# A recommendation tower on one NeuronCore: eleven tables looked up by one-hot products, gram in halves, identity transposes in TensorE's waits

## The chip, the core and the metric

The kernel runs on one NeuronCore of a Trainium2 chip, written directly in Bass: every engine has its own instruction list, and semaphores written by hand join them. The metric is the device time in microseconds (us) of one execution; lower is better.

## The reference

For each of 512 samples the kernel looks up one row of 128 numbers in each of 26 tables (8 with 1000 rows, 11 with 1250, 6 with 12500, one with 125000), puts the dense input of 128 numbers beside them, takes all dot products of different pairs of the 27 vectors, and sends these 351 numbers and the dense input through three layers:

```python
all_emb = jnp.concatenate([bottom_output[:, None, :], embeddings], axis=1)
gram = jnp.einsum('bfd,bgd->bfg', all_emb, all_emb)
z = gram[:, _TRIU_I, _TRIU_J]                      # 27 * 26 / 2 = 351
h = jnp.concatenate([z, r_bottom_output], axis=1)  # 479
h = jnp.maximum(h @ W_top1 + b_top1, 0.0)          # 512
h = jnp.maximum(h @ W_top2 + b_top2, 0.0)          # 256
y = h @ W_top3                                     # 1
```

## The kernel before, in words

**Two ways to a table row.** Twelve tables are looked up, fourteen are gathered. A lookup is a matrix product: a table lies in SBUF as 8 or 10 chunks of 128 rows, and for each chunk a one-hot matrix of 128 rows by 512 samples says which sample wants which row. The table is split in two parts, `high` (ScalarE, `split_high`, L487) and `low` (VectorE, `split_low`, L628), so that two products in the fast fp32r form give the row in full precision. Tables go in six groups of two (`GROUPS`, L28), with 8, 10, 8, 10, 8 and 8 chunks. VectorE makes most one-hot chunks (L624), both tables of a group at once (1024 wide); ScalarE makes the last of each group, two where a group has ten (`ACT_CHUNKS`, L36), each with two instructions, Abs (L507) and Relu (L510). The chunks stand in a ring of 8 buffers (`RING`), so making one waits for TensorE to have used the one eight before. For a chunk TensorE does two `high` products (L328) and two `low` ones (L333), 512 wide. When a group is done ScalarE copies its two PSUM banks into `featT` (`lookup_to_feat`, L513); groups take turns on the banks psH and psZ. The last group is multiplied in two halves of 256 samples (blocks 0 and 1, then 2 and 3). The ids that the one-hots are compared with are spread over all partitions by DMA (`ids_o`); those of group 0 are issued by ScalarE's queue at the very start (L560), all other loads by SyncE.

**The gathers.** GpSimd gathers the other tables with one indirect DMA for each table and block of 128 samples (L293), in blocks 0 to 3. They wait for `ids_g`, a small load at the head of SyncE's queue. TensorE transposes them in units of four tables (`transposes`, L344) into one of two PSUM banks psT in turn, and ScalarE or VectorE copies a unit to `featT` (`unit`, L522 and L637). A unit with number n waits for the copy of unit n-2. The dense input is transposed into psT[1] (L437) and copied by ScalarE in two instructions (L567, L568); the next unit in psT[1] waits for these (`bottomT_ready`).

**The blocks.** For each of the four blocks TensorE makes the gram: 128 samples, each a 27 by 27 product (L370), 64 of them into each of two banks. Profile rows of such a full fp32 product count it twice. ScalarE takes out the first half (L530), VectorE the second (L643); VectorE transposes the gram in three instructions (L651, L655, L657), ScalarE and VectorE pick the pairs (L536, L664, L665), TensorE transposes the pairs (L386), both copy them out, and then come layer 1 (L401, L407: 16 products), relu, layer 2 (L419: 8 products), relu, layer 3 (L427) and the copy of y (L558). The gram stands in eight pieces of 16 products (`gram_piece`): block 0's between chunks of the last lookup, blocks 1 to 3 between the products of layer 1 of the block before (`beside`). At the start TensorE does 24 transposes of the identity (`WARM`, L433) whose results nobody reads.

The order of the work on each engine is the order of the code; nothing else sorts it.

Of the kernel before, what the change touches and what calls it, by code (L numbers as in the profile page):

```python
# [15 lines left out]
P = 128  # L16
# [11 lines left out]
GROUPS = [SMALL[0:2], MEDIUM[0:2], SMALL[2:4], MEDIUM[2:4], SMALL[4:6], SMALL[6:8]]  # L28
# [7 lines left out]
ACT_CHUNKS = [1 if c == 8 else 2 for c in CHUNKS]  # L36
TABLE_AT = [sum(ROWS[f] for f in (ONEHOT + GATHERED)[:n]) for n in range(TABLES)]
GROUP_OF = [g for g, group in enumerate(GROUPS) for _ in group]

# [21 lines left out]
WARM = 24  # L61
PIECES = 8
# [3 lines left out]
AFTER = [[0], [1, 2], [3, 4], [5, 6], [7]]  # L66

def chunks_before(g):

    return sum(CHUNKS[:g])
# [40 lines left out]
def build(nc, ids_gather, ids_onehot, bottom, table_rows, w1_pairs, w1_bottom, b1, w2, b2, w3, out):  # L112
    with ExitStack() as ctx:
# [10 lines left out]
        ids_o = sb("ids_o", [P, len(GROUPS), WIDE * BATCH], I16)  # L124
# [77 lines left out]

        def lookup_bank(k, half=None):

            g = GROUP_OF[k] + (half or 0)
            return (psH if g % 2 == 0 else psZ)[k - len(sum(GROUPS[:GROUP_OF[k]], []))]
# [40 lines left out]
        def _(sp):  # L247
            def load_ids(g):
                sp.dma_start(ids_o[:, g, :], ids_onehot[g:g + 1, :].to_broadcast([P, WIDE * BATCH]))\
                    .then_inc(ids_o_in[g], 16)  # L250
# [16 lines left out]
            for g in range(2, NGR):  # L267
                load_ids(g)
                for n in range(len(GROUPS[g])):
                    load_table(len(sum(GROUPS[:g], [])) + n)  # L270
# [39 lines left out]
        def _(pe):  # L310
            def lookup(g, half=None, chunks=None):

                first = len(sum(GROUPS[:g], []))
# [22 lines left out]

            def units_out(n):
# [19 lines left out]
            def gram_piece(t, piece):  # L357

                h = piece * 2 // PIECES
                each = Q // PIECES  # L360
                if piece == 0:
                    units_out(NU * t + NU - 1)
                    pe.wait_ge(lookup_out, NGR if t < BLOCKS // 2 else NGR + 1)
                if t > 0 and piece % (PIECES // 2) == 0:
                    pe.wait_ge(gram_act if h == 0 else gram_dve, t)
                for i in range(piece * each, (piece + 1) * each):
                    n = i % HALF
                    for j in range(NQ):
                        sample = featT[:, t, i, j, 0:FEATS]
                        last = nc.tensor.matmul(psG[h][Q * j:Q * j + FEATS, n * FEATS:(n + 1) * FEATS],  # L370
                                                sample, sample, start=True, stop=True)
                if (piece + 1) % (PIECES // 2) == 0:
                    last.then_inc(gram_done, 1)
# [16 lines left out]
            def layer1(t, outs, beside=None):  # L390
# [3 lines left out]
                products = len(outs) * (ZCH + 1)  # L394
                at = 0
                for n in outs:
                    if n >= 2:
                        pe.wait_ge(h1_act if n == 2 else h1_dve, 2 * t + 1)
                    for c in range(-1, ZCH):
                        if c < 0:  # L400
                            last = nc.tensor.matmul(h1_psum(n), w1b_sb[:, n * P:(n + 1) * P], bottomT[:, bass.ts(t, P)],  # L401
                                                    start=True, stop=False)
                        else:
                            if n == 0 and c == 0:
                                pe.wait_ge(pairsT_act, t + 1)
                                pe.wait_ge(pairsT_dve, t + 1)
                            last = nc.tensor.matmul(h1_psum(n), w1p_sb[:, c, n * P:(n + 1) * P], pairsT[:, c, :],  # L407
                                                    start=False, stop=(c == ZCH - 1))
                        if c == ZCH - 1:
                            last.then_inc(h1_done, 1)  # L410
                        at += 1
                        if beside is not None and at * PIECES % products == 0:
                            gram_piece(beside, at * PIECES // products - 1)
# [18 lines left out]
            for n in range(WARM):  # L432
                nc.tensor.transpose(psT[0][:, n % 4, :], ident[:], ident[:])  # L433
# [5 lines left out]
            transposes(0, 0)  # L439
            lookup(1)  # L440
            transposes(0, 1)
            transposes(0, 2)
            lookup(2)
            transposes(0, 3)
# [329 lines left out]
```

## Time and profile before

| | us |
|---|---|
| median of 3 runs | 135.84 |
| lowest, highest of them | 135.13, 136.87 |
| the profiled execution, device time | 133.04 |
| its span, first to last instruction | 131.2 |
| TensorE busy | 111.3 |
| VectorE, ScalarE, GpSimd busy | 69.4, 60.7, 61.5 |
| mean granted TensorE clock | 0.96 of full |

PE is TensorE's products, PEld its weight loads, DVE VectorE, ACT ScalarE, POOL GpSimd, SP SyncE. A product's duration holds its way through the array, so several overlap, and the distance of two starts tells what one costs in a row. Busy time is no measure of what an engine could still take. The chain that ended last is the list of pieces of work that, followed back from the last instruction, each released the next.

### The profile page before, as it was taken

Reading aid. Unit: us, or ns where it says so; the run is one execution under the profiler, and the core shown is the slowest. Engines: PE = TensorE matmul, PEld = TensorE weight load, DVE = VectorE, ACT = ScalarE, POOL = GpSimd, SP = SyncE. Lnnn points to the kernel's source line nnn. Section 1 sums busy time; section 2 is a strip of 40 time slices with the busy share of each in tenths; the row PEclk is TensorE's granted clock in tenths of the full one; section 3 lists DMA queues with packets and bytes.
Section 4 is the critical chain, followed back from the end, with each engine's and each line's share of the span. In section 5 each row is a group of like instructions: output and inputs, shape, how many; then the busy total and the mean of one; then the engine's idle time right before and its main releaser. Section 6 shows DMA issues by size and latency. Waiting matters only on the chain.

```text
span 131.2 us, 3562 instructions
## 1 busy us (share of the span) xinstructions
PE 111.3 (85%) x1568; PEld 90.3 (69%) x1568; DVE 69.4 (53%) x104; ACT 60.7 (46%) x85; POOL 61.5 (47%) x64
## 2 busy tenths in 40 slices
PE   4838999987999999999798679985899878876793
PEld 4715788855868877879686558873788567664791
DVE  3299895794499696695000961085011952029221
ACT  3087307996996996978720421214111141202211
POOL 2488887887787788878778777000000000000000
PEclk9975799999999999999999999999779999999999
DMA  4999998358149993112122122000000000000000
GB/s 56 300 401 370 388 306 280 107 167 305 51 82 347 271 229 96 45 42 60 52 51 65 41 60 65 25 0 0 5 5 5 0 0 5 0 5 0 5 0 1
DMA packets 6541, 14.09 MB, mean 107 GB/s; under 512 B 1822, under 2 KB 2846, under 8 KB 6526
## 3 DMA queue, kind: packets, MB, share of 16 engines
q1 hardware_dynamic: 4590, 9.93, 23.1%
q0 software_dynamic: 1792, 3.67, 9.5%
q10 hardware_dynamic: 144, 0.26, 1.6%
q8 instruction: 12, 0.20, 0.6%
q14 instruction: 3, 0.02, 0.1%
HBM read 13.86 MB, written 0.00 MB: 106 GB/s over the span
## 4 chain that ended last, share of the span: by engine, by line
PE 52%; ACT 22%; DVE 14%; issue 7%; DMA 4%; DVEq 0%; ACTq 0%
PE psH L407 12%; PE psG L370 9%; PE psH L328 8%; PE psH L333 8%; ACT onehot L510 5%; ACT onehot L507 5%; DVE gramT L651 5%; ACT high L493 5%; ACT featT L518 4%; DMA ids_o<-ids_onehot 4%; PE psH L401 3%; PE psT L354 3%; ACT featT L524 3%; DVE onehot L624 2%; PE psZ L386 2%
## 5 line engine op out<-in xcount | busy, mean ns | idle before, releaser
L293 POOL DMA_INDIRECT emb<-table_rows,ids_g x56 | 60.7, 1084 | 20.0 <-issue 16.5
L624 DVE TENSOR_SCALAR onehot<-ids_o,row_of 128x1024 fp32r<-128x1024 int16 x44 | 30.8, 751 | 11.5 <-PE psH L333 4.7
L328 PE MATMUL psH<-onehot,high 128*128 128x512 f32 (+1 forms) x64 | 20.6, 402 | 3.0 <-ACT high L493 2.6
L333 PE MATMUL psH<-onehot,low 128*128 128x512 f32 (+1 forms) x64 | 19.6, 386 | 0.6 <-DVE low L633 0.6
L407 PE MATMUL psH<-pairsT,w1p_sb 117*128 117x128 f32 x96 | 17.8, 302 | 1.7 <-DVE pairsT L671 1.7
L328 PE MATMUL psZ<-onehot,high 128*128 128x512 f32 (+1 forms) x56 | 16.3, 371 | 2.6 <-ACT onehot L510 2.6
L678 DVE TENSOR_SCALAR h1T<-psH,b_sb 128x128 f32<-128x128 f32 x8 | 2.8, 351 | 27.7 <-PE psH L407 27.7
L370 PE MATMUL psG<-featT 128*27 128x27 f32 x1024 | 14.5, 193 | 2.2 <-issue 2.1
L328 PEld LDWEIGHTS psH<-onehot,high 128*128 128x128 f32 x64 | 11.8, 199 | 6.4 <-DVE onehot L624 2.3
L633 DVE TENSOR_TENSOR low<-table,high 128x1024 fp32r<-128x1024 f32 (+1 forms) x12 | 15.2, 1306 | 1.6 <-ACT high L493 1.5
L493 ACT ACTIVATE high<-table 128x1024 fp32r<-128x1024 f32 (+1 forms) x12 | 13.1, 1140 | 5.7 <-DMA table<-table_rows 5.7
L333 PE MATMUL psZ<-onehot,low 128*128 128x512 f32 (+1 forms) x56 | 15.6, 359 | 0.0
L407 PEld LDWEIGHTS psH<-pairsT,w1p_sb 117*128 117x128 f32 x96 | 13.5, 198 | 2.9 <-ACT pairsT L542 1.2
L370 PEld LDWEIGHTS psG<-featT 128*27 128x27 f32 x1024 | 11.0, 107 | 6.4 <-issue 3.3
L333 PEld LDWEIGHTS psH<-onehot,low 128*128 128x128 f32 x64 | 12.2, 200 | 3.7 <-DVE low L633 1.6
L328 PEld LDWEIGHTS psZ<-onehot,high 128*128 128x128 f32 x56 | 9.6, 189 | 5.2 <-ACT onehot L510 4.1
L333 PEld LDWEIGHTS psZ<-onehot,low 128*128 128x128 f32 x56 | 10.0, 189 | 1.6
L518 ACT ACTIVATE featT<-psH 128x512 f32<-128x512 f32 (+1 forms) x8 | 7.3, 1037 | 6.7 <-PE psH L333 6.7
L548 ACT ACTIVATE h1T<-psH,b_sb 128x128 f32<-128x128 f32 x8 | 2.9, 367 | 15.1 <-PE psH L407 15.1
L507 ACT ACTIVATE onehot<-ids_o,minus_row 128x1024 fp32r<-128x1024 int16 x8 | 9.2, 1154 | 0.0
L354 PE MATMUL psT<-ident,emb 128*128 128x128 f32 x56 | 8.0, 275 | 1.3 <-ACT featT L524 1.3
L643 DVE COPY gram<-psG 128x432 f32<-128x432 f32 x4 | 2.4, 607 | 12.6 <-PE psG L370 12.6
(44 smaller groups left out, 106.0 us busy)
## 6 DMA issues: line engine op xcount, KB each, us to landing
table<-table_rows SPq DMA_DIRECT2D x8, 512.0 KB, 5.2
table<-table_rows SPq DMA_DIRECT2D x4, 640.0 KB, 7.0
ids_o<-ids_onehot SPq DMA_DIRECT2D x5, 256.0 KB, 6.4
emb<-table_rows,ids_g POOLq DMA_INDIRECT x56, 3.1
w1p_sb<-w_pairs SPq DMA_DIRECT2D x1, 702.0 KB
w_sb<-w SPq DMA_DIRECT2D x1, 512.0 KB
ids_o<-ids_onehot ACTq DMA_DIRECT2D x1, 256.0 KB, 4.8
bottom_sb<-bottom SPq DMA_DIRECT2D x1, 256.0 KB, 8.1
```

Of the source, the lines that this page charges most:

```text
L293: nc.gpsimd.indirect_dma_start(out=emb[:, slot, :], out_offset=None, in_=table_rows[:], in_offset=bass.IndirectOffsetOnAxis(ap=ids_g[:, t ...
L328: nc.tensor.matmul(lookup_bank(k, half)[:, n0:n1], high[k % SPLIT][:, c, :], ring[:, k - first, n0:n1], start=(c == 0), stop=False)
L333: last = nc.tensor.matmul(lookup_bank(k, half)[:, n0:n1], low[k % SPLIT][:, c, :], ring[:, k - first, n0:n1], start=False, stop=(c == CHUN ...
L354: last = nc.tensor.transpose(psT[n % 2][:, m, :], emb[:, slot, :], ident[:])
L370: last = nc.tensor.matmul(psG[h][Q * j:Q * j + FEATS, n * FEATS:(n + 1) * FEATS], sample, sample, start=True, stop=True)
L407: last = nc.tensor.matmul(h1_psum(n), w1p_sb[:, c, n * P:(n + 1) * P], pairsT[:, c, :], start=False, stop=(c == ZCH - 1))
L493: nc.scalar.activation(high[k % SPLIT][:, 0:CHUNKS[g], :], table[k % RAW][:, 0:CHUNKS[g], :], ACT.Copy)\
L507: nc.scalar.activation(chunk, ids_o[:, g, :], ACT.Abs, bias=minus_row[:, which, c:c + 1]).then_inc(distance_ready, 1)
L510: nc.scalar.activation(chunk, chunk.bitcast(F32), ACT.Relu, scale=-1.0, bias=1.0)\
L518: last = nc.scalar.activation(dense_to(k, t0, t1), by_block(lookup_bank(k, half)[:, t0 * P:t1 * P]), ACT.Copy)
L624: nc.vector.tensor_scalar(onehot[at % RING][:].rearrange("p w b -> p (w b)"), ids_o[:, g, :], row_of[:, which, c:c + 1], None, ALU.is_equal)\
L633: nc.vector.tensor_tensor(low[k % SPLIT][:, 0:n, :], table[k % RAW][:, 0:n, :], high[k % SPLIT][:, 0:n, :].bitcast(F32), ALU.subtract)\
```

## The change

- **Tables.** Group 3 keeps one of its two tables, so eleven are looked up and fifteen gathered; there are 60 gathers instead of 56, and the last unit of a block has three tables instead of two. Group 3's one-hots are 512 wide.
- **ScalarE's chunks.** ScalarE makes one chunk in every group (`ACT_CHUNKS`), VectorE the rest. In the last group ScalarE makes its chunk before it copies group 4's banks; before, after.
- **Start.** ScalarE waits for `ids_g` before it issues the load of group 0's ids, so that this load and ScalarE's work behind it start later. The identity is transposed 35 times instead of 24.
- **Units.** Two units instead of one stand between lookups 0 and 1, and one instead of two after later ones (`AFTER`); units (2,1) to (3,3) go to other places.
- **Gram.** It goes in two halves of 64 products. Block 0's halves stand between chunks 2|3 and 5|6 of the last lookup, block 1's right behind it with a unit ahead of each, block 2's within layer 1 of block 1, block 3's alone after layer 3 of block 2. Layer 1 is not mixed with gram pieces any more.
- **Identity transposes.** 12 stand ahead of unit (3,3) and 32 ahead of the pair transposes of block 3 (`keep_warm`).
- VectorE and ScalarE have their copies in the order that this needs. The helper `FIRST` and the layout of `ids_o` follow from the odd number of tables.

```diff
-GROUPS = [SMALL[0:2], MEDIUM[0:2], SMALL[2:4], MEDIUM[2:4], SMALL[4:6], SMALL[6:8]]
+GROUPS = [SMALL[0:2], MEDIUM[0:2], SMALL[2:4], MEDIUM[2:3], SMALL[4:6], SMALL[6:8]]
...
-ACT_CHUNKS = [1 if c == 8 else 2 for c in CHUNKS]
+ACT_CHUNKS = [1 for c in CHUNKS]
...
-WARM = 24
-PIECES = 8
+WARM = 35
...
-AFTER = [[0], [1, 2], [3, 4], [5, 6], [7]]
+AFTER = [[0, 1], [2, 3], [4], [5], [6]]
...
+            def keep_warm(bank, count):
+
+                for n in range(count):
+                    nc.tensor.transpose(bank[:, 0, :], ident[:], ident[:])
...
-            def gram_piece(t, piece):
-
-                h = piece * 2 // PIECES
-                each = Q // PIECES
-                if piece == 0:
+            def gram_half_products(t, h):
+
+                if h == 0:
                     units_out(NU * t + NU - 1)
                     pe.wait_ge(lookup_out, NGR if t < BLOCKS // 2 else NGR + 1)
-                if t > 0 and piece % (PIECES // 2) == 0:
+                if t > 0:
                     pe.wait_ge(gram_act if h == 0 else gram_dve, t)
-                for i in range(piece * each, (piece + 1) * each):
-                    n = i % HALF
+                for n in range(HALF):
...
+            for g in range(1, NGR):
+                for n in AFTER[g - 1]:
+                    transposes(n // NU, n % NU)
+                lookup(g, 0 if g == NGR - 1 else None)
             transposes(1, 3)
-            lookup(5, 0)
+            pe.wait_ge(pad_ready, 1)
+            lookup(5, 1, range(0, 3))
+            gram_half_products(0, 0)
+            lookup(5, 1, range(3, 6))
+            gram_half_products(0, 1)
+            lookup(5, 1, range(6, 8))
             transposes(2, 0)
...
+            gram_half_products(1, 0)
             transposes(2, 1)
-            transposes(2, 2)
-            transposes(2, 3)
+            gram_half_products(1, 1)
             pair_transposes(0)
...
+            units_out(3 * NU + 1)
+            keep_warm(psT[1], 12)
+            transposes(3, 3)
+            gram_half_products(3, 0)
+            gram_half_products(3, 1)
+            keep_warm(psT[0], 32)
             pair_transposes(3)
...
-            act.dma_start(ids_o[:, 0, :], ids_onehot[0:1, :].to_broadcast([P, WIDE * BATCH])).then_inc(ids_o_in[0], 16)
+            act.wait_ge(ids_g_in, 16)
+            act.dma_start(ids_of(ids_o, 0), ids_of(ids_onehot, 0).to_broadcast([P, WIDE * BATCH]))\
+                .then_inc(ids_o_in[0], 16)
...
             for g in range(1, NGR):
+                if g == NGR - 1:
+                    encode(g)
                 lookup_to_feat(g - 1)
```

**Where instructions moved, first place: TensorE between lookup 0 and lookup 1, before.** psT1 holds the transposed dense input after the first row, and psT0 the first gathered unit.

```order
L333 MATMUL psH1<-onehot7,low1 128x512
L437 MATMUL psT1<-ident,bottom_sb 128x128 x4
L354 MATMUL psT0<-ident,emb 128x128 x4
L328 MATMUL psZ0<-onehot0,high2 128x512
L328 MATMUL psZ1<-onehot0,high3 128x512
L333 MATMUL psZ0<-onehot0,low2 128x512
```

The same place now:

```order
L340 MATMUL psH1<-onehot7,low1 128x512
L436 MATMUL psT1<-ident,bottom_sb 128x128 x4
L366 MATMUL psT0<-ident,emb 128x128 x4
L366 MATMUL psT1<-ident,emb 128x128 x4
L335 MATMUL psZ0<-onehot0,high2 128x512
L335 MATMUL psZ1<-onehot0,high3 128x512
```

A second unit, which writes psT1, now stands ahead of lookup 1.

**Second place: ScalarE in group 3, before**, from the copy of group 2's banks (psH0, psH1) to its last one-hot for group 3.

```order
L518 ACTIVATE featT<-psH0 128x4x4x32
L518 ACTIVATE featT<-psH1 128x4x4x32
L524 ACTIVATE featT<-psT1 128x128x2
L524 ACTIVATE featT<-psT0 128x128x4
L493 ACTIVATE high0<-table0 128x1024
L493 ACTIVATE high1<-table1 128x1024
L507 ACTIVATE onehot2<-ids_o,minus_row 128x1024
L510 ACTIVATE onehot2<-onehot2 128x1024
L507 ACTIVATE onehot3<-ids_o,minus_row 128x1024
L510 ACTIVATE onehot3<-onehot3 128x1024
```

And now:

```order
L519 ACTIVATE featT<-psH0 128x4x4x32
L519 ACTIVATE featT<-psH1 128x4x4x32
L525 ACTIVATE featT<-psT0 128x128x4
L494 ACTIVATE high3<-table3 128x1024
L494 ACTIVATE high0<-table0 128x1024
L508 ACTIVATE onehot3<-ids_o,minus_row 128x512
L511 ACTIVATE onehot3<-onehot3 128x512
```

One unit and one one-hot chunk fewer stand there, and the one that stays is half as wide.

**Third place: TensorE from layer 1 of block 2 to the pair transposes of block 3, before** (the start of it; pieces of block 3's gram take turns with products of layer 1 seven times more).

```order
L354 MATMUL psT<-ident,emb 128x128 x2
L401 MATMUL psH<-bottomT,w1b_sb 128x128
L370 MATMUL psG<-featT 27x27 x16
L407 MATMUL psH<-pairsT,w1p_sb 128x128
L370 MATMUL psG<-featT 27x27 x16
```

And now, from the end of layer 1:

```order
L411 MATMUL psH<-pairsT,w1p_sb 128x128 x3
L366 MATMUL psT<-ident,emb 128x128 x4
L419 MATMUL psZ<-h1T,w_sb 128x128 x8
L427 MATMUL psH<-h2T,w_sb 1x128 x2
L347 MATMUL psT<-ident 128x128 x12
L366 MATMUL psT<-ident,emb 128x128 x3
L379 MATMUL psG<-featT 27x27 x128
L347 MATMUL psT<-ident 128x128 x32
L394 MATMUL psZ<-ident,pairs 117x128 x3
```

The whole gram of block 3 stands behind layer 3 of block 2, with identity transposes ahead of the unit that it needs and behind it.

## Rows read from the trace of the kernel before

**Rows 1.** The page: busy time by engine, and the gathers' group.
```profile
PE 111.3 (85%) x1568; PEld 90.3 (69%) x1568; DVE 69.4 (53%) x104; ACT 60.7 (46%) x85; POOL 61.5 (47%) x64
...
L293 POOL DMA_INDIRECT emb<-table_rows,ids_g x56 | 60.7, 1084 | 20.0 <-issue 16.5
```

**Rows 2.** Timeline of 0 to 9 us: start, length, engine, line, [idle before].
```profile
0.74 0.40 ACTq L560 DMA_DIRECT2D ids_o<-ids_onehot  x1
...
1.71 4.29 PE L433 MATMUL psT<-ident 128*128 128x128 f32 x24 [1.71 <-POOL ident L287]
...
4.85 1.10 POOL L293 DMA_INDIRECT emb<-table_rows,ids_g  x1 [3.20 <-DMA ids_g<-ids_gather]
...
5.62 3.46 DVE L624 TENSOR_SCALAR onehot<-ids_o,row_of 128x1024 fp32r<-128x1024 int16 x5 [3.15 <-DMA ids_o<-ids_onehot]
...
8.04 0.68 PE L328 MATMUL psH<-onehot,high 128*128 128x512 f32 x1 [2.05 <-ACT high L493]
```

**Rows 3.** DMA queues in 1.5 to 2.5 us: packets, MB, share of 16 engines.
```profile
q10 hardware_dynamic: 43, 0.09, 58.7%
q1 hardware_dynamic: 109, 0.02, 14.5%
```

**Rows 4.** Chain that ended last, 17 to 35 us: start, length, what.
```profile
17.18 0.45 PE psH L328 x2
...
19.90 0.44 PE psT L437 x4
...
21.77 2.08 ACT featT L518 x2
...
24.44 1.85 ACT high L493 x2
26.29 1.04 ACT onehot L507
...
33.62 1.37 ACT featT L524 x2
```

**Rows 5.** Windows: stretch, length, PE, PEld, DVE, ACT, POOL busy (starts), PEclk, DMA share, GB/s.
```profile
19.51:64.47 44.96, 41.97 (x210) 33.98 (x209) 32.03 (x40) 38.11 (x42) 35.20 (x33) 1.00 0.52 156
66.43:72.24 5.81, 5.32 (x270) 4.53 (x269) 0.00 (x0) 0.53 (x1) 4.59 (x5) 1.00 0.24 61
77.89:85.99 8.10, 8.01 (x287) 6.64 (x287) 0.70 (x2) 1.27 (x3) 3.48 (x4) 1.00 0.16 45
88.00:92.30 4.30, 2.13 (x14) 1.24 (x14) 2.66 (x7) 1.68 (x5) 0.00 (x0) 1.00 0.00 0
93.00:97.20 4.20, 4.20 (x104) 3.49 (x92) 0.00 (x0) 0.37 (x1) 0.00 (x0) 0.59 0.03 8
...
123.10:126.68 3.58, 3.58 (x32) 3.58 (x33) 0.35 (x1) 0.73 (x2) 0.00 (x0) 1.00 0.02 5
```

**Rows 6.** Chain that ended last, from 72 us to the end.
```profile
72.97 1.91 DVE gramT L651
...
75.88 0.46 ACT pairs L536
...
78.35 0.35 PE psG L370 x32
...
92.29 0.46 PE psH L407 x2
...
107.62 0.91 PE psH L407 x6
...
126.68 1.58 PE psZ L419 x14
...
129.40 0.27 ACT y_sb L558
```

**Rows 7.** L433 alone in 1.7 to 4.6 us: duration ns min/median/max.
```profile
L433 PE MATMUL psT<-ident x14: 367/421/473, 1.7 to 4.5; 128*128 128x128 f32 x14
```

**Rows 8.** The same line in 4.9 to 6.2 us.
```profile
L433 PE MATMUL psT<-ident x10: 272/273/273, 4.7 to 5.7; 128*128 128x128 f32 x10
```

More of the change, by code:

```diff
@@ L35 @@
 MOST = max(CHUNKS)
-ACT_CHUNKS = [1 if c == 8 else 2 for c in CHUNKS]
+ACT_CHUNKS = [1 for c in CHUNKS]
 TABLE_AT = [sum(ROWS[f] for f in (ONEHOT + GATHERED)[:n]) for n in range(TABLES)]
 GROUP_OF = [g for g, group in enumerate(GROUPS) for _ in group]
+FIRST = [sum(len(group) for group in GROUPS[:g]) for g in range(len(GROUPS))]
 ORDER = [0] + [1 + f for f in ONEHOT] + [1 + f for f in GATHERED]
@@ L398, in layer1 @@
                         pe.wait_ge(h1_act if n == 2 else h1_dve, 2 * t + 1)
[L399 to L413, printed above, removed]
+                    nc.tensor.matmul(h1_psum(n), w1b_sb[:, n * P:(n + 1) * P], bottomT[:, bass.ts(t, P)],
+                                     start=True, stop=False)
+                    if n == 0:
+                        pe.wait_ge(pairsT_act, t + 1)
+                        pe.wait_ge(pairsT_dve, t + 1)
+                    for c in range(ZCH):
+                        last = nc.tensor.matmul(h1_psum(n), w1p_sb[:, c, n * P:(n + 1) * P], pairsT[:, c, :],
+                                                start=False, stop=(c == ZCH - 1))
+                    last.then_inc(h1_done, 1)
             def layer2(t):
@@ L431, in _ @@
             pe.wait_ge(ident_ready, 1)
-            for n in range(WARM):
-                nc.tensor.transpose(psT[0][:, n % 4, :], ident[:], ident[:])
+            keep_warm(psT[0], WARM)
             lookup(0)
@@ L465, in _ @@
+            transposes(2, 2)
             layer2(0)
             layer3(0)
+            pair_transposes(1)
+            layer1(1, range(0, 1))
+            transposes(2, 3)
+            layer1(1, range(1, 2))
+            gram_half_products(2, 0)
+            layer1(1, range(2, 4))
+            gram_half_products(2, 1)
+            layer2(1)
             transposes(3, 0)
-            pair_transposes(1)
-            layer1(1, range(0, N1), beside=2)
-            layer2(1)
             layer3(1)
@@ L472, in _ @@
             transposes(3, 1)
+            pair_transposes(2)
+            layer1(2, range(0, N1))
             transposes(3, 2)
-            pair_transposes(2)
-            layer1(2, range(0, 2))
-            transposes(3, 3)
-            layer1(2, range(2, 4), beside=3)
             layer2(2)
             layer3(2)
+            units_out(3 * NU + 1)
[4 more added lines that the diff above has]
+            keep_warm(psT[0], 32)
@@ L596, in _ @@
             relu1(1, 2)
+            unit(3, 0)
             relu2(1)
@@ L599, in _ @@
             pick_pairs(2)
-            unit(3, 2)
             pairsT_to_sbuf(2)
```

92 lines of the change are left out of this document (39 added, 53 removed).

## The prediction

> **What bounds the kernel now.** The page comes first: TensorE is busy 111.3 of 131.2 us, and no other engine comes near [rows 1]. The chain that ended last then shows that TensorE isn't alone. Up to 64 us it is fed by a chain on ScalarE: copy of two banks, unit, two `high` splits, one-hot [rows 4]. After that each block goes once through gram, VectorE's transposes, the pick, three layers [rows 6]. The windows tell what each stretch holds [rows 5]. Three stretches follow.
>
> *Start.* VectorE waits until 5.62 for group 0's ids. TensorE has ended its identity transposes at 6.0, idles 2.05 us and then starts lookup 0 [rows 2].
>
> *Lookups 1 to 5, first half, 19.51 to 64.47.* These take 45.0 us [rows 5]. A chunk costs two pairs of 0.45, so 0.90, four transposes cost 0.44 [rows 4]. 36 chunks make 32.4, 8 half-wide ones 3.6, 32 transposes 3.5: 39.5. Some ten handovers at 0.1 to 0.2, seen as the longer first pair behind a wait, are 1.3 (estimate); 4.2 us are TensorE waiting for ScalarE's chunks.
>
> *Blocks.* The first product of layer 1 on pairs starts at 77.89, 92.29, 107.62 and 123.10 [rows 5, 6]: 14.4, 15.3 and 15.5 us for blocks 0 to 2, and 8.1 from there to the end.
>
> **The change part by part, against the profiled execution (133.04, span 131.2).**
>
> *Start.* ScalarE's ids now wait for `ids_g`. Today these two transfers run side by side: GpSimd is released at 4.85 [rows 2], but 109 small packets, with shares of 14.5%, are through by 2.5 us, while the ids' queue holds 58.7% [rows 3]. So `ids_g` waits today for stragglers behind the ids. Alone it should be there at about 3.0 (estimate; at the latest 4.6, 0.2 before GpSimd's start). The ids took from 0.74 to 5.6, 4.9 us; issued at 3.0 to 3.2, and against table packets instead of `ids_g`, with the same 4.9 and 0.2 more they come at about 8.2. VectorE starts 2.7 us later. Bounds: if they come in 4.0 us, +1.5; if `ids_g` lands as today, +4.0. This is on the path: VectorE's first chunks and both `low` splits precede TensorE's stream. Eleven more identity transposes at 0.11 lead to 7.2 and lie in a wait; nobody is queued behind them who could start. The gathers start some 1.5 us earlier.
>
> *One unit more ahead of lookup 1.* It writes psT1, which ScalarE empties last thing before its copy of lookup 0's banks at 21.77 [rows 4]; counting 0.2 by which its operations overlap that is 22.0, 2.5 us after lookup 0's end at 19.51. TensorE has 0.9 us of transposes to do there, so a new wait of 1.6 us. Behind it stands lookup 1. ScalarE's queue (copy, units, splits) is no later for it. Bounds 1.3 to 1.8.
>
> *One table fewer.* 20 products of 0.225: -4.5. Its gathers (four more, 1.38 us each by 60.7 + 16.5 over 56 [rows 1]) end near 87 us, and block 3's last unit is asked for after 100, so GpSimd stays off the path; three more transposes by 64 us are +0.3.
>
> *One chunk of ScalarE a group.* A chunk is twice 1.05 on ScalarE [rows 4]. In group 1 ScalarE needs 2.08 (banks) + 1.4 (two units, as at 33.62) + 2.0 (two splits with a gap) + 2.1 = 7.6 behind the copy of the dense input [rows 4]; TensorE, with 0.5 of transposes, comes to the last chunk after 0.5 + 9 x 0.90 = 8.6: no wait. In group 2 it is 6.8 against 7.1, in group 4 5.9 against 6.7, and in group 5 the chunk is made first, 2.1 against 3.6. All 4.2 us of today's waits go. VectorE makes one more wide chunk in group 1, and nine half-wide ones instead of eight wide ones in group 3; it has 32.0 of 45.0 us busy [rows 5] and hides that. What is late next is group 3, now only 10 x 0.45 = 4.5 us long: ScalarE needs 2.08 (banks), 0.7 (unit), 2.0 (splits) and the half-wide one-hot. That one lies between half, 1.05, and a whole, 2.1; I take 1.45, since a fixed part doesn't halve. Sum with a handover 6.3, against 0.44 + 9 x 0.45 = 4.5 on TensorE: a new wait of 1.9 (1.4 to 2.6).
>
> Together: -4.5 - 4.2 + 1.6 + 1.9 + 0.3 = -4.9, with the start -2.2. The first half of the last lookup ends near 62.3 instead of 64.47.
>
> *To block 0's pairs.* TensorE has 11 transposes (1.2), 8 half chunks (3.6) and now both blocks' gram: 32 rows of products cost 0.35 [rows 6], so a half (128 rows) 1.4 and four 5.6. Sum 10.4. The wait for ScalarE's copies ahead of the first half is 0.2. The rest is handovers and bubbles: the stretch 66.43 to 72.24 holds 2.8 of gram and 1.35 of chunks in 5.81 us, 1.65 over, and TensorE is busy only 5.32 of it though it waits for no engine [rows 5]. I take 1.8 for twice the gram with as many changes (0.8 to 3.3). Pair transposes start at 74.7, the first pair product at 76.2, as pick to product is 2.0 today (75.88 to 77.89), 1.5 of it behind the pick. VectorE's take and transposes of block 0 lie beside block 1's gram. Shift at this mark: -1.7.
>
> *Block 0.* Today layer 1 and gram take 8.1 in turns [rows 5]; alone they are 3.58 [rows 5] and 2.8, so taking turns costs 1.7. Now: layer 1 3.7, unit 0.44, layer 2 1.7, relu to y 1.4 (128.26 to 129.67) [rows 6], pick to product 2.0: 9.25 against 14.4. VectorE's transposes of block 1's gram (1.9) lie beside layer 1 and cost it 0.15. Shift -6.85.
>
> *Block 1.* Layer 1 3.6, unit 0.33, gram 2.8, handovers and bubbles 0.7 (0.3 to 1.2), layer 2 1.7; then unit (3,0) with its copy stands in ScalarE's queue ahead of the relu, 0.44 + 0.7; 1.4; 2.0. Sum 13.7 against 15.3. In the old 15.3 are 1.3 us of lower clock: 93.0 to 97.2 has a granted clock of 0.59 and 104 rows, which at the pace of 77.89 to 85.99 (287 in 8.1) take 2.9 [rows 5]. Shift -8.5.
>
> *Block 2.* Here gram leaves the shadow. Layer 1 3.6, unit 0.44, layer 2 1.7, relu and layer 3 1.1, 12 identity transposes 1.3, unit with copy 1.1, gram 2.8 with 1.0 over (0.2 to 2.0), take 0.7 (72.24 to 72.97), transposes 2.35 (2.9 less the unit copied within), pick to product 2.0. Sum 18.1 against 15.5: +2.6. The 32 identity transposes, 3.5, have the same length as take, transposes and pick and lie beside them; without that cover they would be on the path in full. The 12 aren't hidden: the unit's gathers are long in.
>
> Shift at the end -5.9; the tail of 8.1 stays. Span 125.3, device time 127.1. The median of the runs lies 2.8 above the profiled execution; I subtract the shift from it: 135.84 - 5.9 = **129.9 us**.
>
> **A rule against the identity transposes.** The profile first: in the first 24 of them the duration falls from 421 to 273 ns [rows 7, 8] with nothing but transposes before; the column of the granted clock says 1.00 throughout, but these are durations of 1.2 and 2.4 GHz. The Trainium skill, "TensorE: Matmul & The Clock Gate", Part 4 (PE-mode transpose), says that the full clock doesn't engage for transposes, since they don't count as busy in the same way. By that rule the 32 would leave layer 1 of block 3 at half clock; by this trace they hold it. The trace decides, and the rule's outcome is a rival.
>
> **Rivals.**
>
> *A. The gram runs dense.* If bubbles belong to today's mixing alone, 2.3 us of the 3.5 that I added in three places go, and with ids at +1.5 the shift is -9.4: 126.4. For it: between 77.89 and 85.99 TensorE shows 8.01 busy and no bubble. Against it: there slower products stood between the pieces. Chance 0.18.
>
> *B. New waits eat the gain.* Ids at +4.0, group 3's wait at 2.6, bubbles at their upper ends (+1.5, +0.5, +1.0): +5.0, 134.9, no difference. For it: dense gram is what bubbles stand in. Chance 0.14.
>
> *C. The clock falls in the gaps, slower.* After block 0 and after block 1 TensorE has short work and long waits for relu, pick and copy: some 4 us with about 2 of work. Such a gap, 88.00 to 92.30 with 2.13 busy, came right before today's fall [rows 5]; the ones ahead of blocks 0 and 3 brought none: the granted clock is 1.00 in the windows behind them [rows 5]. A fall costs 1.3 in 4.2 us. To be slower by over 2% it must eat 8.6, so the lower level must hold for some 28 us, from block 0 to the pairs of block 3: then 138.6. Chance 0.06.
>
> *D. The identity transposes don't hold the clock.* Work takes 4.2 for 2.9 us at a mean clock of 0.59 [rows 5], 1.45 times as long, some 1.6 at the lower level itself (estimate). Gram 3 and layers 1 and 2 of the last block are 8.1 us at most, so up to +4.9, of which I take 3.4, since the clock comes back within: 133.3. Chance 0.05; against it stand [rows 7, 8].
>
> **How the numbers follow.** My forecast has 0.57 (its own range 127 to 133). What a measurement of this kernel can tell from no change is 2%, 2.7 us: faster ends at 133.1. The forecast and A give faster nearly whole, with 0.77; B, D and the forecast's edge give no difference 0.17; C gives slower 0.06. The range from 125.8 to 134.6 takes in A and most of B.
>
> **What would show it.** First one-hot on VectorE at 8.3 instead of 5.62; a wait of 1.6 at unit (0,1) for ScalarE; no wait for ScalarE's chunk but in group 3, 1.9 there; first pair products at 76.2, 85.4, 99.1 and 117.2. Wrong it is if the ids come before 7, if gram halves take 1.4 or 2.0 instead of 1.6 to 1.8, or if a granted clock of 0.5 shows behind 60 us.

## The result, and the profile after

| us | median | lowest, highest | runs |
|---|---|---|---|
| changed kernel | 130.52 | 129.53, 132.91 | 5 |
| kernel before, beside it | 135.13 | 134.14, 136.87 | 5 |

The ratio is 0.968 (95% interval 0.960 to 0.976): 4.4 us less, faster (the medians of all runs differ by 4.6). Two repeats beside the experiments gave 0.981 (0.969 to 0.993) and 0.964 (0.953 to 0.974). The profiled execution of the changed kernel took 132.91 us with a span of 131.1, hardly less than the 133.04 of the one before: it was one of the slow ones of its kernel, that one one of the quick ones. So the profiles say where time is spent, and the timed runs how much was won.

Each execution's time goes with its mean granted clock. Executions of the two kernels with the same clock, here and beside the experiments, compare like this (median us, number):

| mean granted clock | 0.90 | 0.925 | 0.936 | 0.948 | 0.96 | 0.973 |
|---|---|---|---|---|---|---|
| before | 140.5 (10) | 137.8 (11) | 137.1 (2) | 135.5 (9) | 135.0 (6) | 132.9 (1) |
| changed | none | none | 132.7 (4) | 131.5 (4) | 130.8 (9) | 129.1 (1) |

The six of the kernel before at 0.96 leave out its profiled execution, 133.04 at the same clock. At equal clock the change is worth 3.7 to 4.4 us. The rest of a comparison is how often the clock fell, and that may be the kernel's doing too: 21 of these 39 executions of the kernel before are at 0.925 or lower, none of the 18 of the changed one.

**The page** (busy us and instructions; the gathers; the instruction queue):

```profile
PE 108.3 (83%) x1607; PEld 93.7 (71%) x1607; DVE 67.9 (52%) x105; ACT 52.8 (40%) x79; POOL 64.3 (49%) x68
...
q8 instruction: 12, 0.20, 0.6%
...
L300 POOL DMA_INDIRECT emb<-table_rows,ids_g x60 | 63.5, 1058 | 19.3 <-issue 18.0
```

ScalarE is 7.9 us less busy than in [rows 1], TensorE only 3.0.

**Timeline of the start** (answers to [rows 2]; start, length, engine, line, [idle before]):

```profile
1.71 6.34 PE L347 MATMUL psT<-ident 128*128 128x128 f32 x35 [1.71 <-POOL ident L294]
...
2.67 0.37 ACTq L562 DMA_DIRECT2D ids_o<-ids_onehot  x1
...
2.92 1.10 POOL L300 DMA_INDIRECT emb<-table_rows,ids_g  x1 [1.27 <-DMA ids_g<-ids_gather]
...
10.51 2.19 DVE L630 TENSOR_SCALAR onehot<-ids_o,row_of 128x1024 fp32r<-128x1024 int16 x3 [8.04 <-DMA ids_o<-ids_onehot]
...
11.37 0.73 PE L335 MATMUL psH<-onehot,high 128*128 128x512 f32 x2 [3.32 <-DVE onehot L630]
```

`ids_g` is there by 2.67, a little ahead of the forecast 3.0, and GpSimd starts 1.9 us earlier. But the ids of group 0, issued at 2.67, take 7.7 us and not 4.9: VectorE's first one-hot starts at 10.51, 4.9 later than in [rows 2]. The queues (packets, MB, share of 16 engines) tell why. First the stretch 2.5 to 6 us, then 6 to 7 and 7 to 9:

```profile
q1 hardware_dynamic: 323, 1.09, 92.6%
...
q1 hardware_dynamic: 55, 0.11, 81.8%
q10 hardware_dynamic: 7, 0.01, 3.7%
...
q1 hardware_dynamic: 132, 0.52, 70.3%
q10 hardware_dynamic: 105, 0.20, 26.4%
```

q1 is SyncE's queue with the tables, q10 ScalarE's with the ids. Until 6 us q10 moves nothing. In the kernel before it had most of the start [rows 3].

**Timeline of the lookups**, the only two waits of TensorE from lookup 1 to the first half of the last:

```profile
27.05 0.66 PE L366 MATMUL psT<-ident,emb 128*128 128x128 f32 x4 [1.18 <-ACT featT L571]
...
50.61 0.50 PE L335 MATMUL psZ<-onehot,high 128*128 128x512 f32 x1 [1.19 <-ACT onehot L511]
```

These are the two new waits of the forecast, 1.2 us each. In the kernel before the same stretch has five waits for ScalarE's wide one-hots, 0.41, 0.94, 0.40, 0.29 and 0.94 us, 2.98 together; all five are gone.

**Chain that ended last, from 72 us** (answers to [rows 6]; start, length, what):

```profile
72.60 0.77 issue
...
75.54 1.67 issue
77.20 1.15 PE psG L379 x63
...
79.88 1.62 PE psH L411 x6
...
90.96 0.91 PE psH L411 x6
...
104.02 0.91 PE psH L411 x6
...
112.51 0.70 issue
113.20 2.07 PE psG L379 x125
115.28 1.91 issue
117.18 0.51 PE psG L379 x31
...
122.93 0.91 PE psH L411 x6
```

The four L411 rows are the first pair products of blocks 0 to 3. "issue" within a row of gram products is TensorE standing still with nothing to wait for: 0.77, 1.67 and 1.91 us here, and 0.37 in block 2's gram at 97.00. Only the 0.70 at 112.51 has another cause, the unit that VectorE copies. With them block 1's two gram halves take 2.6 and 3.3 us, block 3's two together 4.5; block 0's take 1.7 each.

**Windows** (answers to [rows 5]; stretch, length, PE, PEld, DVE, ACT, POOL busy, PEclk, DMA share, GB/s):

```profile
24.61:63.35 38.74, 36.37 (x191) 30.52 (x190) 29.51 (x41) 29.66 (x35) 30.31 (x27) 1.00 0.50 155
...
79.88:90.96 11.08, 9.61 (x60) 8.87 (x60) 4.99 (x10) 2.58 (x7) 3.62 (x4) 0.77 0.12 31
...
78.00:85.00 7.00, 6.82 (x63) 6.50 (x54) 4.11 (x6) 1.12 (x4) 4.89 (x6) 0.51 0.21 52
```

Lookups 1 to 5 now take 38.7 instead of 45.0 us. Behind the standstill at 75.54 the granted clock is 0.51, the lower level, for 7 us.

### The profile page after: what moved, and what is told of

It is laid out like the page before. It is cut to its first block, busy times and chain, and to the rows that moved or that the text cites. A ratio compares the mean times of both kernels' runs of the same rounds, so it can differ in the third digit from the quotient of the medians.

```text
span 131.1 us, 3637 instructions
## 1 busy us (share of the span) xinstructions
PE 108.3 (83%) x1607; PEld 93.7 (71%) x1607; DVE 67.9 (52%) x105; ACT 52.8 (40%) x79; POOL 64.3 (49%) x68
## 4 chain that ended last, share of the span: by engine, by line
PE 70%; DVE 8%; DMA 7%; issue 7%; ACT 7%; DVEq 0%; ACTq 0%
PE psH L340 11%; PE psH L335 10%; PE psH L411 10%; PE psG L379 9%; DMA ids_o<-ids_onehot 6%; PE psZ L335 6%; PE psZ L340 6%; PE psZ L419 5%; PE psT L366 5%; PE psH L405 3%; DVE onehot L630 2%; PE psZ L394 2%; PE psH L427 2%; DVE low L639 2%; DMA ids_g<-ids_gather 1%
## 5 line engine op out<-in xcount | busy, mean ns | idle before, releaser
L300 POOL DMA_INDIRECT emb<-table_rows,ids_g x60 | 63.5, 1058 | 19.3 <-issue 18.0
L630 DVE TENSOR_SCALAR onehot<-ids_o,row_of 128x1024 fp32r<-128x1024 int16 (+1 forms) x46 | 30.1, 706 | 14.4 <-DMA ids_o<-ids_onehot 8.0
L411 PE MATMUL psH<-pairsT,w1p_sb 117*128 117x128 f32 x96 | 15.6, 306 | 1.5 <-DVE pairsT L677 1.5
L379 PE MATMUL psG<-featT 128*27 128x27 f32 x1024 | 12.3, 193 | 5.5 <-issue 5.4
L411 PEld LDWEIGHTS psH<-pairsT,w1p_sb 117*128 117x128 f32 x96 | 13.9, 218 | 2.3 <-ACT pairsT L543 1.2
L335 PE MATMUL psZ<-onehot,high 128*128 128x512 f32 (+1 forms) x46 | 13.7, 360 | 1.2 <-ACT onehot L511 1.2
L340 PE MATMUL psZ<-onehot,low 128*128 128x512 f32 (+1 forms) x46 | 13.3, 353 | 0.0
L347 PE MATMUL psT<-ident 128*128 128x128 f32 x79 | 11.6, 316 | 1.7 <-POOL ident L294 1.7
L347 PEld LDWEIGHTS psT<-ident 128*128 128x128 f32 x79 | 10.9, 166 | 2.0 <-POOL ident L294 1.7
L335 PEld LDWEIGHTS psZ<-onehot,high 128*128 128x128 f32 x46 | 8.0, 189 | 2.6 <-ACT onehot L511 1.6
L525 ACT ACTIVATE featT<-psT 128x512 f32<-128x512 f32 (+1 forms) x12 | 7.1, 613 | 6.6 <-PE psT L366 6.6
```

Of the source, the lines that this page charges most:

```text
L300: nc.gpsimd.indirect_dma_start(out=emb[:, slot, :], out_offset=None, in_=table_rows[:], in_offset=bass.IndirectOffsetOnAxis(ap=ids_g[:, t ...
L335: nc.tensor.matmul(lookup_bank(k, half)[:, n0:n1], high[k % SPLIT][:, c, :], ring[:, k - first, n0:n1], start=(c == 0), stop=False)
L340: last = nc.tensor.matmul(lookup_bank(k, half)[:, n0:n1], low[k % SPLIT][:, c, :], ring[:, k - first, n0:n1], start=False, stop=(c == CHUN ...
L347: nc.tensor.transpose(bank[:, 0, :], ident[:], ident[:])
L525: nc.scalar.activation(unit_to(t, u), unit_from(t, u), ACT.Copy).then_inc(feat_act, 1)
L630: nc.vector.tensor_scalar(chunk_of(g, c), ids_of(ids_o, g), row_of[:, which, c:c + 1], None, ALU.is_equal)\
```

## The experiments

Ratios are to the kernel before, run beside each.

**1. The changed kernel again**, with four others on one chip.

> The changed kernel once more, for a second profile. Theory 1 (the clock fell at random in the first profile): span 127.5 to 129, the granted clock is 1.00 behind block 0's gram, the first one-hot of VectorE again at 10.5 us and idle stretches marked issue again stand within the gram of blocks 0, 1 and 3, 4 to 6 us in all. Theory 2 (the fall belongs to the change, because of the stalls in block 1's gram): the clock is at 0.5 for some 6 us behind it again and the span is 131.

131.20 us (7 runs), ratio 0.981 (0.969 to 0.993). First pair products at 79.2, 89.4, 102.4, 122.6; the clock fell at 79 to 83 and again at 116 to 120. The marks repeat within 1.6 us.

**2. Ids at once.**

```diff
-            act.wait_ge(ids_g_in, 16)
```

> The changed kernel without ScalarE's wait for ids_g ahead of its ids load. Theory 1 (the late ids delay the whole kernel one for one): first one-hot at 5.6 instead of 10.5, all marks up to block 0's pairs 4.5 to 5 us earlier, time about 125.5, 4 to 5 us below the changed kernel. Theory 2 (the wait pays for itself, since gathers start 1.9 us earlier and the TensorE wait is filled with identity transposes): within 1 us of the changed kernel.

125.93 us (6), ratio 0.939 (0.924 to 0.953), 5.3 less than the changed kernel beside it. The timeline:

```profile
6.40 3.41 DVE L629 TENSOR_SCALAR onehot<-ids_o,row_of 128x1024 fp32r<-128x1024 int16 x5 [3.92 <-DMA ids_o<-ids_onehot]
```

4.1 us come at the first one-hot (10.51 less 6.40), and the first gram comes 4.9 us earlier than in experiment 1 (60.41 against 65.30). So the later load is on the path in full. At equal clock the gain is 3.2 to 3.7 us (127.1 at 0.959, 125.9 at 0.973); the rest goes with a clock that fell less. The wait costs about as much as the whole change wins.

**3. No identity transposes** but the 35 at the start.

```diff
-            keep_warm(psT[1], 12)
...
-            keep_warm(psT[0], 32)
```

> The changed kernel without the 12 and the 32 identity transposes around block 3's gram (their results are read by nobody). Theory 1 (they hold the clock): the 12 gone gives 1.3 us back, but the clock falls at block 3's layers and takes 2 to 3: slower by 1 to 2 us than the changed kernel. Theory 2 (the clock holds without them): faster by 1.3 us, clock 1.00 at the end.

130.45 us (6), ratio 0.980 (0.965 to 0.995), 0.75 less than experiment 1, within the spread. The windows show what they hold off:

```profile
114.00:116.00 2.00, 0.00 (x0) 0.00 (x0) 1.87 (x3) 0.00 (x0) 0.00 (x0) 0.62 0.00 0
116.00:118.00 2.00, 0.94 (x4) 0.93 (x5) 1.35 (x5) 0.72 (x2) 0.00 (x0) 0.50 0.00 0
```

TensorE stands still, the clock falls, and the last part (first pair product of block 3 to the end) takes 9.3 instead of 8.2 us. Without the 12 the gram comes earlier, yet its standstill grows to 2.66. What is saved and what is lost are about the same. At equal clock this kernel is the shorter one by 1.3 us at 0.947 (130.2 against 131.5) and 2.2 at 0.934 (130.45 against 132.7), but its clocks are 0.921 to 0.947 where experiment 1 has 0.935 to 0.961. So each theory has a part: the transposes cost time and give back clock.

**4. Twelve tables looked up again.**

```diff
-GROUPS = [SMALL[0:2], MEDIUM[0:2], SMALL[2:4], MEDIUM[2:3], SMALL[4:6], SMALL[6:8]]
+GROUPS = [SMALL[0:2], MEDIUM[0:2], SMALL[2:4], MEDIUM[2:4], SMALL[4:6], SMALL[6:8]]
```

> The changed kernel with twelve tables looked up and fourteen gathered again. Theory 1 (TensorE and ScalarE bind): 20 products more, 4.5 us, and the wait of 3.1 us for ScalarE in group 3 goes: slower by 1.5 to 2.5 us. Theory 2 (TensorE alone binds): slower by 4.5 us less 0.3 for the transposes. Theory 3 (the gathers bound it): not slower at all.

134.50 us (13), ratio 1.005 (0.996 to 1.013): 3.3 more than experiment 1. At the first gram it is 4.0 later. The table is 4.5 of products, less the 1.2 us wait that its going brings in group 3, and with it ScalarE is late by 0.40 once more: 3.7. The 3.3 lie between the first two theories; the third is out.

**5. Small products that need nobody**, to ask whether TensorE can run dry of instructions: 160 products of the gram's form, of the identity, ahead of lookup 0. The one wait for the identity lies before them.

```diff
+            for n in range(160):
+                nc.tensor.matmul(psT[0][0:FEATS, 0, 0:FEATS], ident[:, 0:FEATS], ident[:, 0:FEATS], start=True, stop=True)
```

> The changed kernel with 160 more products of 27 by 27 (320 rows, 640 instructions with their weight loads) between the identity transposes and lookup 0, where TensorE waits for one-hots anyway; they read only the identity, write only a psT bank that nobody reads then, and wait for nothing. 
138.25 us in one run. Timeline, then the window behind:

```profile
8.13 5.35 PE L434 MATMUL psT<-ident 128*27 128x27 f32 x188
15.42 5.19 PE L434 MATMUL psT<-ident 128*27 128x27 f32 x132 [1.95 <-issue]
```

```profile
15.42:20.50 5.08, 5.08 (x132) 5.08 (x131) 2.70 (x4) 0.12 (x1) 3.86 (x5) 0.66 0.64 220
```

In the middle of identical products, with no operand or semaphore to come, TensorE idles 1.95 us, and the clock is lower behind it. The pace was not the expected one: 28 ns a row where the gram takes 9 to 11, which may be because all of these write one place. There was one gap, not several. So theory 2 is out, since these products have no operands to wait for, and theory 1 holds in kind. The page of this kernel has 15 packets on the instruction queue instead of 12, three more for 640 more instructions. The first of them comes at 12.9 us, just ahead of this gap.

That queue ties it up. 12 packets bring 0.20 MB, 16 KB each. TensorE has 1607 products and 1607 weight loads, so if nearly all are its own, a packet holds some 260 of them: 128 rows of gram with their weight loads, which run in 1.4 us dense. In the changed kernel's profile no packet comes from 113 to 114.5; from 114.5 to 116 there is one (packets, MB, share):

```profile
q8 instruction: 1, 0.02, 4.3%
```

It comes near 114.8, and the gap ends at 117.2. The gap stands behind 222 rows, not at a half's end (128), where the semaphores are. No two packets of q8 in this profile are closer than about 3.4 us.

Where the gap stands can be checked over the other kernels, since each edit shifts block 3's gram in TensorE's list of instructions. One row is one product with its weight load:

| kernel | rows ahead of block 3's gram, against the changed kernel | rows of the gram ahead of its gap |
|---|---|---|
| changed, five profiles (also 2 and 8) | same | 222 |
| without the identity transposes (3) | 12 fewer | 234 |
| twelve tables looked up (4) | 20 more, 4 fewer | 206 |
| 160 small products (5) | 320 more | 158 |

```profile
112.99 0.36 PE L379 MATMUL psG<-featT 128*27 128x27 f32 x22 [2.66 <-issue]
...
119.87 0.67 PE L379 MATMUL psG<-featT 128*27 128x27 f32 x50 [2.61 <-issue]
...
122.02 1.01 PE L379 MATMUL psG<-featT 128*27 128x27 f32 x98 [1.91 <-issue]
```

These are experiments 3, 4 and 5; the 22, 50 and 98 rows behind the gap leave 234, 206 and 158 of 256 ahead of it. The first two shifts come out exactly: 222 + 12 and 222 - 16. The third does with two steps of 128: 222 - 320 + 256. Within block 1 the two gaps of the changed kernel are 127 rows apart (78, 4 transposes, 45). So the gaps stand at fixed places of the list, which lie about 128 rows apart, one packet's worth, or a multiple of that, whatever the products there read, write or wait for. That is shown. That the packets' pace then sets the length of a gap is still inferred; nothing here changes the pace itself.

**6. Block 3's gram within layer 1 of block 2**, in halves, its units before it, no 12 and no 32. ScalarE's and VectorE's copies go in the order that this needs.

```diff
-            layer1(2, range(0, N1))
+            layer1(2, range(0, 1))
             transposes(3, 2)
...
+            layer1(2, range(1, 2))
+            transposes(3, 3)
+            layer1(2, range(2, 3))
+            gram_half_products(3, 0)
+            layer1(2, range(3, 4))
+            gram_half_products(3, 1)
```

> The changed kernel with block 3's gram in two halves within layer 1 of block 2, as block 2's is within block 1's, units (3,2) and (3,3) ahead of it, and without the 12 and 32 identity transposes. Theory 1 (instruction supply plus an exposed gram): the idle 1.9 to 2.2 us in it fall to 0.5 or less, layer 1, 2 and 3 of block 2 cover VectorE's transposes, block 2 takes 13 to 13.5 us instead of 18.9 to 20.2: 5.5 to 6.5 us faster than the changed kernel, about 124.5. Theory 2 (supply binds wherever the gram stands): the idle moves along, only the 1.3 us of the 12 and some of the exposed gram come back: 2 to 3 us faster.

130.15 us (6), 0.9 less than the changed kernel on the same chip (12). From its chain:

```profile
106.68 1.04 issue
...
109.28 1.89 issue
...
116.83 1.62 PE psH L411 x6
```

Block 2 takes 15.8 (101.04 to 116.83) instead of 18.9, but the standstills stay, and the clock then falls, so that the last part takes 11.2 instead of 8.2. Three are won and three lost in this profile, at a clock of 0.933. At 0.958 the kernel took 126.75 (1 run), 4.0 less than the changed one at that clock, and at 0.946 129.86, 1.6 less. Theory 2 is right that the standstills move along; the time is not what either said.

**7. Experiments 2 and 6 together.**

> The kernel of e_gram3_inside, and ScalarE's wait for ids_g taken out. Theory 1 (the two gains lie in different places and add): 5 us of the start and 6 of block 2: 119.5 to 120.5. Theory 2 (a fall of the clock takes part of it): 121 to 123.

124.92 us (6), ratio 0.918 (0.908 to 0.928): above both theories. It is 6.2 less than the changed kernel (12), where the two edits alone gave 5.3 and 0.9, so they add, but experiment 6 had not given its six.

**8. A later second unit.**

```diff
-AFTER = [[0, 1], [2, 3], [4], [5], [6]]
+AFTER = [[0], [1, 2], [3], [4, 5], [6]]
```

> The changed kernel with the order of units behind the lookups as before at the first place: unit (0,1) stands behind lookup 1, so that lookup 1 doesn't wait for ScalarE to empty psT1. Theory 1 (that wait of 1.2 us is on the path): lookup 1 starts 1.2 to 1.6 us earlier and the time falls by about 1.2, unless ScalarE's chunk of group 1 is then late. Theory 2 (ScalarE's chunk takes the wait's place): no difference.

129.82 us (6), ratio 0.944 (0.931 to 0.957). The wait of 1.18 ahead of lookup 1 is gone, nothing takes its place, and the first gram comes 1.9 us earlier (63.30 against 65.18). The gram gives some back: its largest gap is 1.75 in block 1 and 2.46 in block 3. The time falls by 1.3 against the changed kernel (12), but at equal clock by 0.5 or less (130.3 against 130.8 at 0.96, 131.7 against 131.5 at 0.947). So the wait is on the path up to the gram; what is left of it at the end is not shown.

**9. The front of the change with the rear of before**: start, eleven tables, ScalarE's chunks and units as changed; gram in pieces of 16 within layer 1 and no later identity transposes, as before, and the later copies in the order of before.

```diff
-            gram_half_products(1, 0)
-            transposes(2, 1)
-            gram_half_products(1, 1)
...
-            layer1(0, range(0, N1))
+            layer1(0, range(0, N1), beside=1)
...
+            layer1(1, range(0, N1), beside=2)
...
+            layer1(2, range(2, 4), beside=3)
```

> The changed kernel with the front of the change (start, eleven tables, one chunk of ScalarE, units, up to the first half of the last lookup) and the rear of the kernel before (gram in eight pieces of 16, blocks 1 to 3 of it within layer 1, no identity transposes behind the start). Theory 1: front and rear both gain, as in my sum (front -2.2, rear -3.7): this run lies 3 to 4 us above the changed kernel and 1 to 2 below the kernel before. Theory 2: the rear gains nothing, since the profiled rears were 67.8 (changed) and 66.7 us (before) long, and all that the change won is the front's: then it is as fast as the changed kernel or up to 1 us faster, and the difference to before is -3 to -4.5.

133.78 us (6), ratio 0.983 (0.977 to 0.988), 2.7 more than the changed kernel beside it (131.09). At a clock of 0.96 and 0.948 it took 132.4 and 133.1, where before takes 135.0 and 135.5. So the front is worth 2.3 to 2.6 us, the rear 1.6: theory 1 holds in kind, the rear's part is smaller than the 3.7 of the sum. The timeline has the first pair products:

```profile
77.60 0.46 PE L420 MATMUL psH<-pairsT,w1p_sb 117*128 117x128 f32 x2 [0.39 <-DVE pairsT L680]
...
91.81 0.46 PE L420 MATMUL psH<-pairsT,w1p_sb 117*128 117x128 f32 x2 [0.46 <-DVE pairsT L680]
```

Blocks 0 and 1 take 14.2 and 14.9 us here, and the largest standstill in a gram is 0.78 (0.74 in the kernel before, 1.02 in experiment 10).

**10. One ScalarE chunk a group in the kernel before**, nothing else.

```diff
-ACT_CHUNKS = [1 if c == 8 else 2 for c in CHUNKS]
+ACT_CHUNKS = [1 for c in CHUNKS]
```

> The kernel before with one ScalarE chunk in every group, nothing else. Theory 1: the 4.2 us in which TensorE waited for ScalarE in lookups 1 to 5 go nearly whole, since nothing else is late there: -3 to -4.2 us. Theory 2: with wide chunks VectorE or the ring of eight buffers takes the place of ScalarE, or the rear gives the time back: 0 to -1.5 us.

134.98 us (6), ratio 0.994 (0.985 to 1.003), which is inconclusive by itself. The waits that are left in its lookups:

```profile
37.97 0.73 PE L328 MATMUL psH<-onehot,high 128*128 128x512 f32 x2 [0.43 <-ACT onehot L510]
...
61.88 0.39 PE L328 MATMUL psZ<-onehot,high 128*128 128x256 f32 x1 [0.93 <-ACT onehot L510]
```

The first gram comes at 64.43 instead of 66.43: 2.0 us, not 4.2. Of the 2.98 us of waits, 1.36 are left. ScalarE still makes group 5's chunk behind group 4's banks here, and two wide units and splits stand ahead of group 2's. In the changed kernel these two go as well: `encode` stands ahead of the banks in group 5, and ahead of group 2's chunk one table is split, not two. At equal clock the edit is worth 1.3 to 2.3 us (136.5, 134.9, 133.1 at 0.925, 0.936, 0.948), but none of its runs is above 0.948, where four of eleven of before beside it are; in the profiled one the last part takes 9.7 us instead of 8.1. So the size lies between the theories, and the rest of the 4.2 is not this edit's.

**11. The best of it**: experiments 2, 6 and 8 together.

> The changed kernel with three edits together: group 0's ids issued at once (alone -5.3 against the changed kernel), units after lookups as [0], [1, 2], [3], [4, 5], [6] (alone -1.4 to -2 at the first gram), block 3's gram in layer 1 of block 2 (alone -0.5 to -1). Theory 1: the gains lie in different stretches and add: -7 to -8 against the changed kernel, 123 to 124 us, ratio to before 0.90 to 0.91. Theory 2: they don't all add, because the supply of instructions and the clock behind it take back what the gram gains: as fast as the first and the third together, 0.915 to 0.925.

121.65 us (6), ratio 0.898 (0.893 to 0.902). It beats the changed kernel by 9.4 us and theory 1 by one; at a clock of 0.97 it took 121.7 (2 runs) where the changed one took 129.1 (1), at 0.946 125.4 (1) against 131.5 (4). So at equal clock the gains add to 6 to 7.5, and the rest is a clock that fell less. Its chain:

```profile
71.00 0.91 PE psH L411 x6
...
79.89 0.91 PE psH L411 x6
...
93.99 0.91 PE psH L411 x6
...
102.23 1.89 issue
...
109.78 1.62 PE psH L411 x6
```

With the clock at 1.00 in it, block 0 takes 8.9 us. The gaps in gram remain.

**12. The changed kernel once more**, beside 9 to 11.

> The changed kernel itself beside these three, so that they can be compared with it on one chip. Both theories: ratio to before 0.965 to 0.985, the clock at its lower level behind 76 us in some stretch of the profile, first pair products near 79.5, 90, 103 and 122.5.

131.09 us (6), ratio 0.964 (0.953 to 0.974). Timeline around the 32 identity transposes, then the windows:

```profile
112.07 2.07 PE L379 MATMUL psG<-featT 128*27 128x27 f32 x222 [0.69 <-issue]
116.05 0.43 PE L379 MATMUL psG<-featT 128*27 128x27 f32 x34 [1.91 <-issue]
116.41 5.38 PE L347 MATMUL psT<-ident 128*128 128x128 f32 x32
121.62 0.49 PE L394 MATMUL psZ<-ident,pairs 128*117 128x128 f32 x3
```

```profile
117.00:119.00 2.00, 2.00 (x13) 2.00 (x12) 1.86 (x2) 0.00 (x0) 0.00 (x0) 0.56 0.03 8
119.00:121.00 2.00, 2.00 (x13) 2.00 (x12) 1.57 (x5) 0.45 (x1) 0.00 (x0) 0.58 0.00 0
121.00:123.00 2.00, 1.55 (x15) 1.39 (x14) 0.42 (x1) 0.28 (x1) 0.00 (x0) 1.00 0.00 0
```

Behind the gap of 1.91 the clock falls while the transposes run: it is granted in full from 116.4 to 117, at 0.50 from 117.5 to 120.5, and in full again from 121, all with transposes alone. They take 5.4 us instead of 3.7 and end at 121.79, 1.1 us after the pick (120.68): now they are themselves on the path. The same gap of 1.91 in the first profile brought no fall, the granted clock is 1.00 behind it; why it comes in one and not in the other stays open.

## Why the prediction was right, and where its steps were not

The forecast of 129.9 us stands 0.6 from the median, and its kind, faster, held. The sum was -5.9 us, the measured difference -4.4 (-4.6 by medians). Several of its terms missed, in both directions, and two of the three signs that I had named for being wrong came: gram halves of 2.6 and 3.3 us where 2.0 was the limit, and a granted clock of 0.5 behind 60 us. So the total is right with steps that are not.

| first pair product of block | 0 | 1 | 2 | 3 |
|---|---|---|---|---|
| predicted | 76.2 | 85.4 | 99.1 | 117.2 |
| profile after | 79.9 | 91.0 | 104.0 | 122.9 |
| ids at once (2) | 74.4 | 84.0 | 97.0 | 117.1 |

- **Start**: forecast +2.7, bounds +1.5 to +4.0; measured +4.9 at the first one-hot, outside the bounds. `ids_g` landed at 2.65, forecast 3.0. The step that failed is "with the same 4.9 and 0.2 more": behind started table packets ScalarE's queue got nothing until 6 us (that the tables' packets held it up is read from the order in time; no run here moves them). It is the largest miss. Without the added wait (2), the marks are 0.6 to 2.6 us behind the forecast's less its 2.7.
- **Unit ahead of lookup 1**: forecast a wait of 1.6, measured 1.18; its whole removal (8) gave 1.9 at the first gram.
- **Lookups**: -4.9 forecast from one end of the stretch to the other, -6.2 measured (38.7 against 45.0). The wait in group 3 is 1.2 in the timeline, and the group takes 6.0 instead of the 4.5 of its products, so 1.5 against 1.9 forecast. The table itself, 4.5 of products, is borne out by 4. The 4.2 us of waits were what was left of the 45.0 less products and handovers; the timeline marks 2.98. They went, but one chunk a group alone takes 1.6 of them and 2.0 us of time (10); the narrower group and the earlier last chunk take the rest.
- **To block 0's pairs**: 13.9 forecast, 16.5 measured. I had allowed 1.8 for bubbles and handovers; 0.77 and 1.67 us are two standstills alone. What is over the work comes to 4.4 and not 1.8, outside the 0.8 to 3.3 that I gave; the last 2 us of it are also at the lower clock.
- **Block 0**: 9.25 forecast, 11.1 measured, since the clock was at 0.51 from 78 to 85 us. With the clock full it is 8.9 (11), so the parts were right. The forecast had no fall of the clock there; C had one, with 0.06.
- **Block 1**: 13.7 and 13.1. **Block 2**: 18.1 and 18.9 (20.2 and 19.9 in the repeats); the standstill of 1.9 is at the upper end of what I gave (2.0). **Tail**: 8.1 and 8.2.
- **The 32 identity transposes**: "lie beside" held in the first profile (3.7 us) and not in the repeats (5.4 in both). The reason to expect cover was right and the cover too thin: when the clock falls they last longer than what they hide behind. Leaving them out costs as much as it saves (3).
- **Rivals**: A is out, dense gram has more standstill, not less. B had part of the truth (start and bubbles), yet the lookups gave more than I had. Of C the falls occurred, several times, but each for 3 to 7 us and not 28, and in the changed kernel's three profiles behind standstills in the gram, not in the waits for relu, pick and copy that C named. Of D a part occurred: in both repeats the clock falls within the 32 transposes, behind the gap in the gram, so they don't keep it up there; but it comes back while they run. The Trainium skill, "TensorE: Matmul & The Clock Gate", Part 4 (PE-mode transpose), says that full clock doesn't engage for transposes. The windows of experiment 12 speak against it: with transposes alone from 116.4 to 121.6, the granted clock goes from 0.56 and 0.58 to 1.00.

So the time came out near the forecast by luck as much as by the sum, because misses cancelled: the lookups gave 1.3 more than my sum and cover some of the start's 2.2 and of the standstills. By medians the shift was 1.3 too large, and before's median beside this run was 0.7 below the one that I started from, which leaves 0.6.

What stays open: at the first gram the profile of experiment 9 is where the one of before is (66.42, 66.43), yet its timed runs are 2.4 us shorter at equal clock. The profiled execution of before, with 133.04, is 2 us below the six others at its clock. I have no profile of a usual one and can't say in which stretch these 2 us lie. That the packets' pace sets the length of the gaps also stays an inference; their place is shown (5). And nothing here shows what decides whether the clock falls behind a standstill.

## What to carry to other kernels

Price a load that is put behind another by when its queue gets its first packets, not by its old length: here a wait that freed one small load cost 5.3 us by medians (3.2 to 3.7 at equal clock), about as much as a table less in the lookups saved or more (3.3). Ahead of packing many small products together, look at the instruction queue: other work between them is not only overhead, it may be what lets the instructions arrive. And when two profiles disagree with the timed runs, group the executions by mean granted clock before explaining anything, and keep in mind that the change itself may move that clock.

## What the runs showed of the hardware that I had not expected

- TensorE stands still for up to 2.7 us in long stretches of 27-column products, with operands and semaphores in place; in the mix with 128-column products the largest was 1.02. The place is fixed in the list of instructions: it moved by exactly the 12 or 16 rows that an edit took out or put in ahead of it. A packet of the instruction queue is 16 KB, and in the changed kernel's profile none came sooner than about 3.4 us after the one before.
- A load issued on a second queue at 2.67 us, behind two loads of tables and one of ids issued on the first, moved its first packet at 6.4 us and took 7.7 us; issued at 0.74, ahead of them, it took 4.8 to 5.6.
- With nothing but identity transposes running, the clock came back from 0.50 to full (12).
- Executions of one and the same kernel on one chip differ by up to 8.6 us (132.9 to 141.5, kernel before), and their mean granted clock (0.974 to 0.902) goes with it.
